# Constant products on TensorE in four of its waits, in a four-layer image network

**Trace summary.** One profiled execution on the slowest core, in us unless ns is written; L12 is line 12 of the kernel. 1 busy time (PEld: TensorE's weight loads), 2 busy tenths in 40 slices (PEclk: granted clock), 3 DMA queues, 4 the chain that ended last, 5 costly groups with the idle time before them and its releaser, 6 DMA issues. The chain is left out here.

```text
span 2566.6 us, 33305 instructions
## 1 busy us (share of the span) xinstructions
PE 2125.8 (83%) x12104; PEld 1191.4 (46%) x12104; DVE 1758.8 (69%) x2880; ACT 1340.8 (52%) x2632; POOL 163.2 (6%) x201
## 2 busy tenths in 40 slices
PE   0988978899689896889868889798986889779896
PEld 0422155589332214559824222566872321356795
DVE  3778975645668888475476888837647789865556
ACT  0577642535467763254446775425554677434464
POOL 1000010200100001030010000111001000011101
PEclk9789978888779998889876999798987799889887
DMA  5300000000130000000021000000013000000001
GB/s 160 71 1 1 1 1 1 1 1 1 51 71 1 1 1 1 1 1 1 26 58 39 1 1 1 1 1 1 1 32 91 1 1 1 1 1 1 1 1 50
DMA packets 14662, 43.24 MB, mean 17 GB/s; under 512 B 4950, under 2 KB 6583, under 8 KB 13848
## 3 DMA queue, kind: packets, MB, share of 16 engines
q1 hardware_dynamic: 14492, 41.01, 6.1%
HBM read 22.91 MB, written 6.29 MB: 11 GB/s over the span
## 5 line engine op out<-in xcount | busy, mean ns | idle before, releaser
L268 DVE SCALAR_TENSOR_TENSOR arena<-arena,lepew 96x1024 f32<-96x1024 f32 x384 | 475.0, 1273 | 0.0
L544 ACT ACTIVATE arena<-ps 128x1024 f32<-128x1024 f32 x384 | 392.5, 1022 | 73.5 <-PE ps L499 69.9
L466 PE MATMUL ps<-arena 128*32 128x512 f32 x1536 | 410.8, 615 | 1.9 <-DVE arena L605 1.5
L466 PE MATMUL ps<-arena,ones 128*32 128x512 f32 x1536 | 410.7, 615 | 0.0
L523 ACT ACTIVATE arena<-ps 128x512 f16<-128x512 f32 x480 | 277.8, 597 | 161.7 <-PE ps L452 161.3
L452 PE MATMUL ps<-arena,query_stack 96*128 96x512 f16 x768 | 271.1, 439 | 70.6 <-DVE partial_max L575 62.5
L575 DVE TENSOR_REDUCE partial_max<-ps 128x1 f32<-128x512 f32 x288 | 196.5, 687 | 164.8 <-PE ps L452 159.4
L499 PE MATMUL ps<-query_stack,arena 97*128 97x512 f16 x768 | 238.1, 392 | 5.6 <-ACT query_stack L527 5.6
L452 PEld LDWEIGHTS ps<-arena,query_stack 96*128 96x128 f16 x768 | 66.2, 107 | 364.5 <-DVE partial_max L575 193.7
L499 PEld LDWEIGHTS ps<-query_stack,arena 97*128 97x128 f16 x768 | 65.8, 100 | 173.9 <-issue 122.0
L1107 PE MATMUL ps<-centering,x_image 96*128 96x96 f32 x768 | 122.0, 312 | 25.7 <-DVE arena L1269 16.9
(11 more groups left out here) (198 smaller groups left out, 3857.1 us busy)
## 6 DMA issues: line engine op xcount, KB each, us to landing
arena<-arena SPq DMA_DIRECT2D x72, 128.0 KB, 2.3
arena<-in_x SPq DMA_DIRECT2D x20, 384.0 KB, 6.1
x_image<-in_x SPq DMA_DIRECT2D x4, 1536.0 KB, 9.3
out<-x_image SPq DMA_DIRECT2D x16, 384.0 KB, 3.0
dft_second<-in_tf SPq DMA_DIRECT2D x1, 3168.0 KB, 17.6
query_stack<-arena SPq DMA_DIRECT2D x36, 64.0 KB, 2.0
idft_first<-in_ui SPq DMA_DIRECT2D x1, 2112.0 KB, 16.2
arena<-in_ffw SPq DMA_DIRECT2D x4, 144.0 KB
```

Of the source, the lines that this page charges most:

```text
L268: return dve.scalar_tensor_tensor(out=dst, in0=src, scalar=m.lepew[:, tap:tap + 1], in1=dst, op0=ALU.mult, op1=ALU.add)
L466: ins = pe.matmul(acc(c, g), w, m.e[:, (2 * r + g % 2) % 4, c * CH:(c + 1) * CH], start=rr == 0, stop=rr == NT // 2 - 1)
L544: act.activation(m.e[:, T % 4, :], slot(T), ACT.Exp).then_inc(s["exped"], 1)
```

**Starting point.**

| what | value |
|---|---|
| median of three executions | 2568.77 us |
| profiled execution, its own time | 2567.86 us |
| span of its trace | 2566.6 us |
| TensorE (PE) busy | 2125.8 us, 83% |
| VectorE (DVE) busy | 1758.8 us, 69% |
| ScalarE (ACT) busy | 1340.8 us, 52% |
| GpSimd (POOL) busy | 163.2 us, 6% |
| mean granted TensorE clock | 0.878 |

**Computes.**

```python
# layer 0: super-token attention: softmax(k q) over 3 heads, a 5x5 depthwise filter, a 3x3 window softmax, projection
x = x + _L0_conv_ref(_gn(x), kv_w, q_w, lepe_w, lepe_b, proj_w, proj_b)
# layer 1: a dense 3x3 convolution, 96 -> 96 channels
x = x + _L1_conv_ref(_gn(x), kernel)
# layer 2: linear attention without softmax, and a quantised feed-forward (96 -> 384 -> 96)
t = _to_tokens(x)
t = t + _L2_attn_ref(_ln_t(t), Wqkv, bqkv, Wff, bff)
t = t + _L2_ffn_ref(_ln_t(t), W1, b1, W2, b2)
# layer 3: FFT over the tokens, a complex diagonal filter, inverse FFT, and a second feed-forward
t = t + _L3_attn_ref(_ln_t(t), w1, ..., r, i, rb, ib, w2, ...)
t = t + _L3_ffn_ref(_ln_t(t), W1, b1, W2, b2)

def _gn(v, G=32, eps=1e-5):      # group norm: mean and variance of 3 channels x 4096 pixels
    g = v.reshape(B_, G, C_ // G, H_, W_)
    m = jnp.mean(g, axis=(2, 3, 4), keepdims=True)
    s = jnp.var(g, axis=(2, 3, 4), keepdims=True)
    return ((g - m) / jnp.sqrt(s + eps)).reshape(v.shape)
```

**Modification.** A new helper lets TensorE multiply a constant bf16 tile (96 x 128) by a constant bf16 tile (96 x 512) into one PSUM bank. No semaphore is raised and the result is read by nobody. It is called with 6 products at the start of each group norm and 10 after its small product; with 12 at the end of the distribution, behind a wait for the last use of the bank; with 16 ahead of the convolution; and with 50 at the end of the last feed-forward phase.

```diff
+def idle_products(pe, m, bank, n):
+
+    for _ in range(n):
+        pe.matmul(m.ps[:, bank * CH:(bank + 1) * CH], m.biasl[:, 0, :], m.biasr.rearrange("p f c -> p (f c)")[:, 0:CH],
+                  start=True, stop=True)
+
@@ group_norm_phase
         def _(pe):
+            idle_products(pe, m, 1, 6)
             pe.wait_ge(s["moments"], 1)
             pe.matmul(m.ps[0:C, 0:2], m.gmean[:, :], st[:, 0:2], start=True, stop=True).then_inc(s["grouped"], 1)
+            idle_products(pe, m, 1, 10)
@@ distribute_phase
                     ins.then_inc(s["out"], 1)
+            pe.wait_ge(s["masked"], G)
+            idle_products(pe, m, 1, 12)
@@ conv_phase
+            idle_products(pe, m, 6, 16)
             for j in range(NCH):
                 convolve(j)
@@ norm_ffn_phase
                         down(i - DOWN)
                         up(i - UP)
+            if dst is not None:
+                idle_products(pe, m, 2, 50)
```

**Outcome.** Run time went up by 1.8%.

The kernel with the change takes 2617.42 us (median of four executions, 2607.92 to 2621.98) against 2571.39 us beside it (2567.49 to 2574.23): a ratio of 1.0175, 95% interval 1.0138 to 1.0212; the medians lie 46.0 us apart. The forecast, 2598 us, had the right direction, but the time lies above its range. The profiled execution took 2607.92 us with a span of 2606.6 us, 40.0 us more than before.

The account below looks back on a forecast made before the run. TensorE was not taken as the bound: it waits for VectorE and the phase boundary. Terms 6.2 + 1.1 + 2 - 1.5 - 0.5 give 7.3 us per image, 29 over four: 2598 us, range 2562 to 2612.

Parts of the forecast that it names:

- The fifty at the end of the last feed-forward phase: End of each image: fifty products take about 12.2 us where 5.97 us are free, so 6.2 us late.
- The first norm: First group norm of each image: ten products take 2.1 us, an estimated half hidden by the norm, so 1 us lost.
- The second norm: Second group norm of each image: ten products take 2.1 us, an estimated half hidden by the norm, so 1 us lost.
- The distribution: End of the distribution: twelve products end at 2271.57, where the boundary was reached at 2270.51, so 1.1 us late.
- The convolution: Start of the convolution: first seven products at full clock give back 1.5 us, as far as VectorE does not hold the next.
- The attention: Attention of each image: gains next to nothing, as its first 14 us did the same work at either clock; put at 0.5 us.
- The strongest way to the other side: Boundary does not wait; full clock carries through attention's and convolution's slow stretches, about 6 us per image: 2545 us; faster 0.17.

**Why the prediction was right in direction and too low.**

The main cause of the measured outcome, 46.0 us between the medians or 1.75% slower (1.38% to 2.12%), is that TensorE's added products last longer than the wait they were put into, at two places, the end of one image and the start of the next, and that no phase of this kernel ends before TensorE has ended. The two places are the fifty at the end of the last feed-forward phase and the sixteen in the first norm of each image. With both taken out and the products in the distribution, in the second norm and ahead of the convolution kept, the kernel took 2574.24 us, a ratio of 1.0024 (0.9988 to 1.0060) to the kernel before. With only the fifty taken out it was 1.0119, with only the first norm's sixteen taken out 1.0094.

- **The fifty at the end of the last feed-forward phase** were forecast to take 12.2 us where 5.97 us were free, 6.2 us too many in each image. They took 12.68 us, and the four phases grew from 189.9 to 218.6 us, 7.2 each; with the fifty as the only change, 6.3 each. This step held. With the fifty cut to 32 columns and all else of the change kept, they took 1.54 us and left the phases at 190.7 us, which shows the mechanism: their time counts, not their number. The Trainium skill states in PSUM — Partial Sum Buffer, Engine vs sequencer instructions, that a drain waits for the engine to go fully idle. The trace agrees: at the end of this phase the third image has a drain on TensorE of 4.05 us that ends at 1966.52, where the fifty end at 1966.49.
- **The first norm** was forecast to grow by about 1 us in each image: ten products of 0.21 us, half hidden by the rest of the norm. This step failed. The four first norms grew from 12.5 to 30.2 us, 4.4 each. The sum took the ten at the full clock without a reason; they ran at the lower one, took 4.43 us where 2.1 were counted, and most of it lay behind the rest of the norm: the attention's first instruction came 3.6 us after the reciprocal, 0.69 before the change, 11.6 us over the four images. And the sum put the six products ahead of the norm's small product at nothing, also without a reason: VectorE waited 1.62 to 3.03 us for the small product instead of 0.63 to 1.07, which is the other 6.1 us. In three of the images TensorE had stood still at the turn of the loop just before (3.87 us in the one shown), in the first image it had done nothing for 60.92 us of setup. That the stop is what lets the clock fall is read from the order of events; no run left the stop out. That the clock makes the norm long is shown by one second norm, which no turn precedes, in the kernel with the norms' products alone: at a granted clock of 0.58 it took 6.44 us, where the other three took 4.02 or 4.03. With the first norm's products left out, and the fifty kept, VectorE waited 0.48 to 0.81 us and these norms took 12.1 us. The Trainium skill gives in TensorE: Matmul & The Clock Gate, Wait — 56ns, not 53.3ns?, 426.7 ns from one product of 512 columns to the next at the lower clock and 215.7 ns at the higher; the trace agrees, with 0.43 us in this norm and 0.22 us in the convolution (2308.67 to 2310.22, seven products).
- **The second norm** was forecast to grow by 1 us and grew by 0.34 (3.69 to 4.03): here the clock was high and the ten products cost next to nothing; most of the 0.34 is the small product, held back by the six ahead of it (VectorE waited 0.83 us for it instead of 0.52 to 0.63). **The distribution** was forecast to end 1.1 us late; in the last image it ended 0.85 us later, counted from TensorE's last product of its proper work, and the four phases grew by 5.8 us, 1.5 each, as the granted clock also went from 0.81 to 0.76 in two of them. Both are small.
- **The convolution** was to give back up to 1.5 us in each image, as far as VectorE does not hold what follows, and the sum took the 1.5 whole. Its first seven products did take 1.55 us instead of 2.99, and nothing came back: VectorE's first addition stands 18.29 us behind its first instruction of the phase, 18.30 before the change, and the four phases took 269.5 us instead of 267.3. This step failed too: its condition decided, and VectorE did hold what follows. The small loss lies in the first and third image (0.98 and 0.92 us): 17 to 27.5 us into the phase, behind VectorE's first additions, their clock was 0.67 instead of 0.84, while it had risen to 1.00 only in the 17 us that VectorE sets.
- **The attention** was put at 0.5 us of gain in each image and gained 3.8 in the profiled execution (1083.6 to 1068.3 us in sum). The forecast looked at the first 14 us, where indeed nothing changed, and left out the stretch 35 to 75 us in, where TensorE is busy most of the time; there the granted clock was 0.74 instead of 0.51 in the last image. It also misread a granted clock of 1.00 for the first image's first 14 us (63.20 to 77.20): the trace's clock record begins only at 70.29 us, and the weight loads stand 0.85 us apart from 64.94 to 70.06 and 0.43 from 70.61 to 71.47, so the clock was at its lower level for half of that stretch. Its conclusion for the 14 us holds all the same, since both images did the same work in them. The gain behind them is not safe. With the fifty shortened to 32 columns and all else of the change kept, the attentions took 1081.9 us; and with the first norm's products left out, the first image's attention, which no added product precedes, took 267.8 us, where the kernel before took 273.1 for the same instructions. So whether the added products gain anything there stays open, and so does what moves the fall of the clock.

The terms of the traces sum up as 28.7 + 17.7 + 5.8 + 1.3 + 2.2 - 15.4, which is 40.3 us, and with the two untouched phases (-1.1), the setup (+0.9) and what follows the last recorded work (-0.2) it is 39.9, as good as the 40.0 by which the spans differ; the forecast had 29. The first norm alone is 13.7 us above its term, the convolution 8.2 above its own, and the attention's gain beyond its term took 13.4 of that back, which is luck: nothing in the forecast stood for it. The profiled execution was the fastest of the four; the medians differ by 6 us more than the profiled spans, and no trace divides these 6 us.

The strongest way to the other side was that the boundary does not wait for the products, and that a TensorE at full clock carries through the slow stretches of the attention and the convolution. The first half is refuted; of the second nothing shows in the convolution, and in the attention a gain that cannot be put down to the products for sure.

**What to carry to other kernels.**

Work that fills an engine's wait is free only if it ends before the other engines reach the next common boundary: set the end of the wait against the end of the slowest other engine (here 5.97 us), not against the engine's own next instruction, and count the products at the clock that they will really get. A higher clock of an engine was worth nothing in a stretch that another engine sets (the convolution's first 18.3 us); what to look for in the profile is a stretch in which the slowed engine is itself busy nearly all the time. Do not count on the higher clock behind a stop that no product fills: behind each of the three turns of the loop the norm's ten products ran 0.43 us apart, although fifty products stood ahead of the turn.

**What the hardware showed that was not expected.**

The turn of the loop stops TensorE for 3.4 to 4.0 us: the traces record its backward branch with 3.38 to 3.87 us at the three turns of the kernel after and with 3.66 to 4.04 in the kernel before, where the branch at the end of the last image, which does not turn, takes 0.08 in both; and VectorE's first instruction behind the turn shown comes 3.35 us after GpSimd's (1967.06 and 1970.41).

The clock also falls in a stretch in which TensorE is busy 36.0 of 40 us (0.51, the attention before the change). An attention took 264.7 to 268.2 us where its mean granted clock was 0.92 to 0.96, and 269.3 to 273.1 us where it was 0.90 to 0.92; kernels and images that run the same instructions fall on either side. The untouched spectral phases went from 437.8 to 458.0 us in sum between the kernels tried here. One trace of this program therefore says little about 10 us, and the ratios of repeated executions are what decides.
